# Row minima as biases of 64-column exponentials in the last attention of a fused decoder

**Trace summary.** One profiled execution on the slowest core, in us unless ns is written; L12 is line 12 of the kernel. 1 busy time (PEld: TensorE's weight loads), 2 busy tenths in 40 slices (PEclk: granted clock), 3 DMA queues, 4 the chain that ended last, 5 costly groups with the idle time before them and its releaser, 6 DMA issues.

```text
span 1595.2 us, 47353 instructions
## 1 busy us (share of the span) xinstructions
PE 1360.4 (85%) x19192; PEld 1104.1 (69%) x19192; DVE 1123.0 (70%) x3503; ACT 940.0 (59%) x2474; POOL 675.7 (42%) x976
## 2 busy tenths in 40 slices
PE   6899999999877999899998999989999873999900
PEld 4788888787765777676676767767767652899800
DVE  3778787878766747788686886778867764455566
ACT  3455655655543587755878658786577861455412
POOL 6514533424206214555154542445523233355566
PEclk9799999999998999999999999999999996899955
DMA  9942212111120001111001110011100001777653
GB/s 329 385 158 81 73 56 77 61 64 51 44 88 25 15 2 29 32 32 36 2 24 34 29 29 16 22 29 29 35 16 16 13 25 56 218 221 229 185 150 92
DMA packets 112635, 124.06 MB, mean 78 GB/s; under 512 B 22048, under 2 KB 85536, under 8 KB 112160
## 3 DMA queue, kind: packets, MB, share of 16 engines
q1 hardware_dynamic: 105760, 107.26, 21.2%
q0 software_dynamic: 6656, 13.78, 2.7%
HBM read 65.72 MB, written 55.28 MB: 76 GB/s over the span
## 4 chain that ended last, share of the span: by engine, by line
PE 56%; DVE 20%; ACT 12%; POOL 6%; issue 4%; DMA 1%; SPq 1%; DVEq 0%; POOLq 0%; ACTq 0%
PE bank L1934 6%; PE bank L1801 5%; ACT P L1219 5%; PE bank L2181 5%; PE bank L2188 4%; PE bank L1786 3%; PE bank L1813 3%; PE bank L1983 2%; PE bank L2057 2%; PE bank L1979 2%; PE bank L1972 2%; DVE gs L1566 2%; PE bank L2022 2%; DVE P L1567 2%; PE bank L1901 2%
## 5 line engine op out<-in xcount | busy, mean ns | idle before, releaser
L1801 PE MATMUL bank<-const,P 128*128 128x128 f32 x1152 | 175.5, 280 | 22.1 <-ACT P L1219 15.2
L1801 PEld LDWEIGHTS bank<-const,P 128*128 128x128 f32 x1152 | 130.3, 142 | 63.4 <-ACT P L1219 30.7
L1219 ACT ACTIVATE P<-bank,gs 128x128 f32<-128x128 f32 x512 | 141.7, 393 | 35.5 <-DVE gs L1556 35.1
L1934 PE MATMUL bank<-XT,wb 128*128 128x256 f32 x512 | 143.8, 398 | 3.7 <-ACT D L1123 1.5
L1227 ACT ACTIVATE PT<-bank 128x512 f32<-128x512 f32 x192 | 111.7, 618 | 25.2 <-PE bank L1801 24.3
L1026 POOL TENSOR_TENSOR P<-P,gs 128x512 f32<-128x512 f32 x64 | 66.2, 1043 | 136.3 <-DVE gs L1603 135.6
L1078 POOL DMA_INDIRECT y_rows<-R,gidx x80 | 76.6, 957 | 95.4 <-DVE R L1741 82.6
L1556 DVE TENSOR_REDUCE gs<-bank 128x4 f32<-128x512 f32 x128 | 83.0, 684 | 36.3 <-PE bank L2057 35.9
L1566 DVE TENSOR_REDUCE gs<-bank 128x8 f32<-128x512 f32 x128 | 87.2, 681 | 28.1 <-PE bank L1786 15.0
L1318 ACT ACTIVATE PT<-bank,Q 128x256 f32<-128x256 f32 x160 | 67.6, 472 | 63.4 <-PE bank L2181 60.6
L1212 ACT ACTIVATE P<-P 128x512 f32<-128x512 f32 x128 | 81.2, 639 | 35.2 <-DVE P L1567 34.6
(11 more groups left out here) (285 smaller groups left out, 3713.5 us busy)
## 6 DMA issues: line engine op xcount, KB each, us to landing
Q<-in_wm SPq DMA_DIRECT2D x40, 578.5 KB, 4.1
rows_x<-blank SPq DMA_DIRECT2D x4, 5016.0 KB, 37.9
y_mid<-PT SPq DMA_DIRECT2D x16, 512.0 KB, 2.8
y_mid<-D SPq DMA_DIRECT2D x16, 512.0 KB, 2.8
XW<-rows_x SPq DMA_DIRECT2D x40, 132.0 KB
wb<-in_wb SPq DMA_DIRECT2D x1, 4228.0 KB, 15.0
V<-in_ctxT SPq DMA_DIRECT2D x32, 128.0 KB, 2.4
P<-y_rows SPq DMA_DIRECT2D x32, 128.0 KB, 2.3
```

Of the source, the lines that this page charges most:

```text
L1219: ins = act.activation(P[s][:, i, 128 * g:128 * g + 128], banks[s][i][:, 128 * g:128 * g + 128], ACT.Exp, bias=gs[s][:, 0, 4 * i + g:4 * i ...
L1801: last = pe.transpose(tile(banks[s][i], t), tile(P[s][:, i, :], t), ident)
L1934: mm(half(s, 2 * (e % 2) + k), tile(B("gu"), 2 * e + k), XT[s][:, :], start=True, stop=True).then_inc(a_up_ps.of(s), 1)
```

**Starting point.**

| | before |
|---|---|
| median of three runs | 1596.79 us |
| profiled execution, its own time | 1597.05 us |
| its span in the trace | 1595.2 us |
| busy in the span: PE, DVE, ACT, POOL | 1360.4, 1123.0, 940.0, 675.7 us |
| chain that ended last, by engine | PE 56%, DVE 20%, ACT 12%, POOL 6%, issue 4% |
| granted TensorE clock, mean | 0.947 |

**Computes.**

```python
q = (x @ Wq + bq).reshape(bsz, seq, H, HD).transpose(0, 2, 1, 3)
k = (x @ Wk + bk).reshape(bsz, seq, H, HD).transpose(0, 2, 1, 3)
v = (x @ Wv + bv).reshape(bsz, seq, H, HD).transpose(0, 2, 1, 3)
...
scores = jnp.einsum('bhqd,bhkd->bhqk', q, k) / sqrt(HD)
attn = jax.nn.softmax(scores, axis=-1)
ao = jnp.einsum('bhqk,bhkd->bhqd', attn, v)
...
x1 = _layernorm(x + attn_out, g1, be1)
```

**Modification.** Steps `fs0` and `fs1` use the functions that the attention with context already used, which take the width of a row as an argument now. VectorE issues one reduction per bank and signals after it; the subtraction is gone. ScalarE issues eight exponentials of 64 columns per bank, each from PSUM with a bias of one column of `gs`, in place of one of 512 columns from `P`. The order of steps on every engine is the same, and so are the scores, the transposes and all else. The banded attention (`as0`, `as1`) keeps its subtraction.

```diff
-            def exps_of_negated(n, s, stage, use):
+            def exps_of_negated(n, s, stage, use, width):
                 for i in range(BANKS):
                     yield part_of(stage, i)
                     act.wait_ge(b_s_sub.of(s), b_s_sub.at(n, s, i + 1, use=use))
-                    for g in range(4):
-                        ins = act.activation(P[s][:, i, 128 * g:128 * g + 128], banks[s][i][:, 128 * g:128 * g + 128], ACT.Exp,
-                                             bias=gs[s][:, 0, 4 * i + g:4 * i + g + 1], scale=-1.0)
+                    heads = 512 // width
+                    for g in range(heads):
+                        ins = act.activation(P[s][:, i, width * g:width * g + width], banks[s][i][:, width * g:width * g + width], ACT.Exp,
+                                             bias=gs[s][:, 0, heads * i + g:heads * i + g + 1], scale=-1.0)
                     ins.then_inc(b_p.of(s), 1)
...
-                    yield from exps(n, s, f"fs{jh}", b_s_sub, b_p, 6 + jh, -1.0)
+                    yield from exps_of_negated(n, s, f"fs{jh}", 6 + jh, SEQ)
...
-            def least_of_negated(n, s, stage, use):
+            def least_of_negated(n, s, stage, use, width):
                 for i in range(BANKS):
                     yield part_of(stage, i)
                     dve.wait_ge(b_s_ps.of(s), b_s_ps.at(n, s, i + 1, use=use))
-                    dve.tensor_reduce(gs[s][:, 0, 4 * i:4 * i + 4], banks[s][i][:, :].rearrange("p (g m) -> p g m", m=128), AX.X,
+                    g = 512 // width
+                    dve.tensor_reduce(gs[s][:, 0, g * i:g * i + g], banks[s][i][:, :].rearrange("p (g m) -> p g m", m=width), AX.X,
                                       ALU.min).then_inc(b_s_sub.of(s), 1)
...
-                    yield from subtract_max(n, s, f"fs{jh}", b_s_ps, b_s_sub, 6 + jh, SEQ, ALU.min)
+                    yield from least_of_negated(n, s, f"fs{jh}", 6 + jh, SEQ)
```

More of the change, by code:

```diff
@@ L1271, in first2 @@
                 for u in range(TB):
-                    yield from exps_of_negated(n, s, f"cs{u}", 2 + u)
+                    yield from exps_of_negated(n, s, f"cs{u}", 2 + u, 128)
                     yield from probs_turned(n, s, f"cp{u}", b_p_ps, b_pT, 2 + u, P[s] if u % 2 else PT[s])
@@ L1555, in least_of_negated, with subtract_max @@
                     dve.wait_ge(b_s_ps.of(s), b_s_ps.at(n, s, i + 1, use=use))
-                    dve.tensor_reduce(gs[s][:, 0, 4 * i:4 * i + 4], banks[s][i][:, :].rearrange("p (g m) -> p g m", m=128), AX.X,
+                    g = 512 // width
+                    dve.tensor_reduce(gs[s][:, 0, g * i:g * i + g], banks[s][i][:, :].rearrange("p (g m) -> p g m", m=width), AX.X,
                                       ALU.min).then_inc(b_s_sub.of(s), 1)
-            def subtract_max(n, s, stage, s_ps, s_sub, use, width, most=ALU.max):
+            def subtract_max(n, s, stage, s_ps, s_sub, use, width):
                 g = 512 // width
@@ L1565, in subtract_max @@
                     mx = gs[s][:, 0, g * i:g * i + g]
-                    st2(dve.tensor_reduce(mx, v, AX.X, most))
+                    st2(dve.tensor_reduce(mx, v, AX.X, ALU.max))
                     dve.tensor_tensor(P[s][:, i, :].rearrange("p (g m) -> p g m", m=width), v,
@@ L1627, in first2 @@
                     for u in (2 * t, 2 * t + 1):
-                        yield from least_of_negated(n, s, f"cs{u}", 2 + u)
+                        yield from least_of_negated(n, s, f"cs{u}", 2 + u, 128)
                 yield "cn"
```

**Estimate beforehand.** TensorE was taken to bound the middle stage (757 of 830 us busy); 13 to 19 us of longer transpose waits less 5 to 10 us of shorter VectorE waits gave plus 3 to 14, likeliest 7: 1603.5 us, range 1592 to 1617.

**Effect.** Slower: a run takes 2.7% more time than it did.

The change makes the kernel 2.7% slower: 1641.63 us median (1636.51 to 1646.22) against 1598.73 us for the kernel before in the same series, ratio 1.0268 with a 95% interval of 1.0252 to 1.0284. The profiled execution took 1636.14 us, its span is 1634.3 us.

What follows compares the result with a forecast made beforehand.

Steps and rivals of the forecast that it cites:

- The cost of eight short exponentials: ScalarE, middle stage: eight passes cost about 1.75 us against 0.54 for one, 1.2 us more per bank, 77 us over 64.
- One small step: Middle stage: the new ScalarE blocks, called longer by 0.6 us, make TensorE's transposes wait 0.2 to 0.3 us each.
- How much of it shows in the end: Middle stage: TensorE's transposes wait 0.2 to 0.3 us for each of 64 new banks, 13 to 19 us.
- the delay of what stands behind a block: ScalarE's fixed order, middle stage: a copy of another group behind a bank starts up to 1.2 us later.
- The relief of VectorE: Middle stage: waits for VectorE get shorter by 5 to 10 us, since 44 us of subtractions leave its order.
- The rival: Middle stage: idle time hangs on VectorE, ScalarE's longer blocks hide behind TensorE's work, kernel ends at 1590 us; faster 0.2.

**Why the prediction was wrong.**

The direction was right, slower, but 1603.5 us (1592 to 1617) was forecast and 1641.63 us measured.

**The cause.** The change holds ScalarE longer. From the start of a PSUM bank's exponentials to the start of the next instruction pass 1.57 us in place of 0.52, 1.05 us more for each of 64 banks, 67 us in all, and in ScalarE's fixed order everything behind such a block starts later: copies out of PSUM and exponentials of other groups, which TensorE needs, and the second bank of a pair. TensorE's waits for ScalarE in the middle stage went from 39.4 to 70.5 us. With nothing changed but seven useless exponentials of 64 columns behind the signal of each bank, a hold 1.02 us longer, the kernel took 1635.23 us against 1596.02 us, 39 of the 43 us that the change costs (by the interval of its ratio 31 to 42 us). Its four executions ranged from 1627.45 to 1639.46 us, and the slower two had the lower mean clock, 0.939 and 0.940 against 0.946 and 0.948; the quicker two alone lost 31 and 35 us. The bank's own later signal is not needed for a loss: with four biased passes of 128 columns per bank and no subtraction, where the signal comes 0.23 us sooner, the kernel took 1606.7 us, still 11 us more.

**The cost of eight short exponentials: about right.** The forecast drew a line through the paces of 128 and 512 columns and got 0.22 us for 64 columns and 77 us for all banks. The trace after shows 0.196 us and 67 us; ScalarE's busy time over the whole span rose by 62 us. One small step doesn't add up: the new blocks, called longer than the existing biased ones by 0.6 us, are longer by 0.7 us by the forecast's own numbers (1.75 us less four times 0.265).

**How much of it shows in the end: this step failed.** The forecast took TensorE for what bounds the stage, put the loss at what its transposes would wait for the new exponentials, 0.2 to 0.3 us per bank, 13 to 19 us, and let the rest of the 77 us hide. It gave no term to the delay of what stands behind a block, although it had named it as up to 1.2 us each. Measured: 43 of 67 us, 64%, come through. The term itself was too small: of the 42.1 us that the transposes now wait for biased exponentials, 26.3 us are for the 64 new banks, 0.41 us each. It had been scaled from the 128 biased banks that were there already, at 0.12 us each; those wait 15.8 us in the change, about as before (15.2 us).

Nor is that term the whole loss, or a sure sign of what it is made of. In a kernel with the exponential cut in eight, the subtraction kept and a signal for every pair, these waits fell from 13.8 to 0.6 us, and it was only 2.5 us quicker than with one signal at the end. With the seven useless exponentials they are 5.3 us, and TensorE waits elsewhere instead: 68.2 us for ScalarE in all.

ScalarE's share by stretches would have warned. The forecast had its mean over the stage, 582 of 830 us, 70%; but in a stretch of 13.48 us with two of the changed banks ScalarE was busy for 12.68 us already, 94%. There it became 14.56 of 14.77 us with the same matmuls of TensorE.

**The relief of VectorE: too large.** 5 to 10 us were set against the loss. With the subtraction gone and one biased pass in its place (with the minimum of the first row only), the kernel took 1595.05 us against 1597.14 us, 2 us. Most of VectorE's 44 us turned into waits: over the same 836 us of the middle stage it was busy for 583.60 us in place of 623.40.

**The rival did not come.** It was a kernel at 1590 us: VectorE's 20% share of the chain against ScalarE's 12% was to mean that VectorE's time was what counted. The share says on whom the present path runs, not what path is a little shorter: after the change ScalarE has 19%.

**A page that bears on the cost.** The Trainium skill, page "ScalarE: Activation LUTs", section "What ACT_TABLE_LOAD costs", gives 186 ns + 0.833 ns per column with immediate scale and bias, about 93 ns more for each pointer operand, and 93 ns of overlap between neighbours. For 64 columns that makes about 146 ns without and 240 ns with a bias tensor, estimates from that page. The trace agrees with the first: 0.146 to 0.149 us in the kernel with the exponential cut in eight and read from SBUF. The biased passes of the change read PSUM and take 0.196 us, less than the second. The Trainium skill, page "Perfetto Trace Analysis", section "Optimizing Scalar/DVE Operations", has an access overhead of ScalarE of about 93 ns on SBUF and 51 ns on PSUM; 240 less the difference of 42 is 198 ns, an estimate too. The runs tell the two parts apart on longer instructions. Those of 512 columns follow each other every 0.52 us from SBUF and every 0.48 us from PSUM without a bias tensor, and every 0.57 us from PSUM with one. Those of 256 columns with a factor per partition take 0.40 us from SBUF and 0.36 us from PSUM.

**What stays open.** The change costs 4 us more than the seven useless exponentials by medians (43 against 39), although its subtractions, worth 2 us, are gone; the intervals of the two ratios, 1.0252 to 1.0284 and 1.0193 to 1.0265, overlap. Against the quicker pair the difference is 8 to 12 us. Whether it is the bank's own lateness isn't settled: earlier signals were tried only at the shorter hold, not in the changed kernel. TensorE was also busy for 8.7 us more in the middle stage of the changed kernel, with the same work, and no run explains that. Whether another order of steps would win time back wasn't tried.

**What to carry to other kernels.**

Where engines run fixed interleaved orders, cost an added block by how long it holds its engine, and compare that with the time in which the engine is free in the very stretches where the block stands; don't take the wait for the block itself as the whole price; a stage mean of 70% hid stretches at 94%. Moving work off an engine that is not short of time gives back almost nothing (here 44 us of VectorE were worth 2 us), and cutting one long pass into many short ones pays the fixed part of each instruction: here 0.52 us became 1.57 us for the same 512 columns. To tell a late signal from a held engine, put useless work behind the signal and see how much of the loss appears; and look at the granted clock of every execution before the shares are compared.

**What the runs showed of the hardware.**

- Exponentials of 64 columns from SBUF with an immediate bias follow each other every 0.146 to 0.149 us, those from PSUM with a bias tensor every 0.196 us, and of 128 columns from PSUM with a bias tensor every 0.25 us (four in 1.00 us). Of 512 columns, one takes 0.52 us from SBUF without a bias tensor and 0.57 us from PSUM with one, and a copy out of PSUM 0.48 us. I had taken one pace for all, and two runs held ScalarE for less than I had meant.
- The loss grew faster than the hold: 11 us for 0.48 us per bank with four biased passes (31 us in all), 21 us for 0.65 to 0.67 us with the exponential cut in eight and the subtraction kept (42 to 43 us), 43 us for 1.05 us in the change (67 us), so from about a third to two thirds of the added time. These kernels differ in their subtraction and their signals too.
- With seven useless exponentials per bank, in an execution of 1639.46 us, TensorE's clock fell to its lower level (1.2 GHz) for 6.8 us in the middle of the stage, after 10 us in which it was busy for 8.14 us; that kernel's mean granted clock was 0.939 to 0.948, and its slower executions are those with the lower clock.
